# Three second-choice dispatches per step of the graph stage, and the first expert tiles prepared one group earlier

## What was changed

The number of second-choice dispatches in a step falls from 4 to 3, in steps 3 to 16; 42 of 64 are then done in the steps. The other 22 stand between the expert tiles from tile 6 on, two in every five tiles, the last one ahead of tile 58's write. On DVE, `copy_block` for tiles 0 and 1 and `norm_slots` for tiles 0 to 3 move from behind the last step's `place_rows` to ahead of it, and `second_norm` of the last group follows `place_rows` directly.

```diff
--- before.py
+++ after.py
@@ -177,7 +177,8 @@
 
         LAST_GATE, LAST_RANKS = 2, 4
 
-        LATE_SECOND = G - 2
+        SECONDS_FROM = 3
+        SECONDS_LEFT = 3 * (G + 1 - SECONDS_FROM)
         TURN_BANK, Y_BANK, FH_BANKS = 5, X2_BANK, 3
 
         x_loaded = [sem(f"x_loaded{g}") for g in range(G)]
@@ -392,6 +393,9 @@
                     rows[k], bass.IndirectOffsetOnAxis(row_idx[:, g, j * TOP_K + k:j * TOP_K + k + 1], 0),
                     payload[:, g * JT + j, 0:WID], None).then_inc(signal, 16)
 
+            def second(n):
+                dispatch(n // JT, n % JT, 1)
+
             def write_tile(i):
                 r = i % RING
                 pool.wait_ge(y_ready, i + 1)
@@ -415,9 +419,8 @@
                 if live(s - 2):
                     dispatch(s - 2, 0, 0)
                     dispatch(s - 2, 1, 0)
-                if live(s - 3) and s - 3 < LATE_SECOND:
-                    dispatch(s - 3, 0, 1)
-                    dispatch(s - 3, 1, 1)
+                if s >= SECONDS_FROM:
+                    second(3 * (s - SECONDS_FROM))
                 for g in STATS_AT.get(s, ()):
                     pow_ln1(g)
                 if live(s + 2):
@@ -425,18 +428,19 @@
                 if live(s - 2):
                     dispatch(s - 2, 2, 0)
                     dispatch(s - 2, 3, 0)
-                if live(s - 3) and s - 3 < LATE_SECOND:
-                    dispatch(s - 3, 2, 1)
-                    dispatch(s - 3, 3, 1)
-
+                if s >= SECONDS_FROM:
+                    second(3 * (s - SECONDS_FROM) + 1)
+                    second(3 * (s - SECONDS_FROM) + 2)
 
             for i in range(NT):
-                if i == LAST_RANKS + 1:
+                late = i - (LAST_RANKS + 2)
+                if late == -1:
                     for j in range(JT):
                         dispatch(G - 1, j, 0)
-                n = (i - LAST_RANKS - 4) // 3
-                if i % 3 == (LAST_RANKS + 4) % 3 and 0 <= n < (G - LATE_SECOND) * JT:
-                    dispatch(LATE_SECOND + n // JT, n % JT, 1)
+
+                n = SECONDS_LEFT + late // 5 * 2 + (late % 5 == 2)
+                if late >= 0 and late % 5 in (0, 2) and n < G * JT:
+                    second(n)
                 if i == TILES:
 
                     for q in range(RING):
@@ -934,6 +938,17 @@
                                               ALU.min, ALU.mult))
                 dve.tensor_scalar(row_tab[:], tile_row[:], float(DUMMY), None, ALU.min).then_inc(tables_ready, 1)
 
+            def copy_block(i, at):
+                after(dve, y_done, i - BLOCKS + 1)
+                dve.tensor_copy(block_w[:, i % BLOCKS, :], experts[:, bass.ds(at, OW2)]).then_inc(block_ready, 1)
+
+            def norm_slots(i):
+                dve.wait_ge(slots_loaded[i % RING], 16 * (i // RING + 1))
+                after(dve, slots_turned, i - AHEAD)
+                row = slot_rows[:, i % RING, :]
+                dve.tensor_scalar(slot_n[:, i % (AHEAD + 1), :], row[:, X2:WID], row[:, MEAN:MEAN + 1], row[:, RSTD:RSTD + 1],
+                                  ALU.subtract, ALU.mult).then_inc(slots_normed, 1)
+
             eps = Chain(dve, eps_chain)
             eps.link(dve.memset(adj_blocks[:], 0.0))
             for s in range(-4, G):
@@ -961,21 +976,16 @@
                     place_adj(s + 4)
                 if live(s + 2):
                     mean_square(s + 2)
+                if s == G - 1:
+
+                    copy_block(0, expert_of(dve, 0))
+                    copy_block(1, expert_of(dve, 1))
+                    for i in range(AHEAD):
+                        norm_slots(i)
                 if live(s - 1):
                     place_rows(s - 1)
                 if s == EARLY_GROUPS:
                     early_table()
-
-            def copy_block(i, at):
-                after(dve, y_done, i - BLOCKS + 1)
-                dve.tensor_copy(block_w[:, i % BLOCKS, :], experts[:, bass.ds(at, OW2)]).then_inc(block_ready, 1)
-
-            def norm_slots(i):
-                dve.wait_ge(slots_loaded[i % RING], 16 * (i // RING + 1))
-                after(dve, slots_turned, i - AHEAD)
-                row = slot_rows[:, i % RING, :]
-                dve.tensor_scalar(slot_n[:, i % (AHEAD + 1), :], row[:, X2:WID], row[:, MEAN:MEAN + 1], row[:, RSTD:RSTD + 1],
-                                  ALU.subtract, ALU.mult).then_inc(slots_normed, 1)
 
             def finish(i):
                 r, k = i % RING, i // TILES
@@ -993,12 +1003,8 @@
                     m = dve.tensor_scalar(y_out[:, r, :], y_bias[:, i % 2, :], weight, None, ALU.mult)
                 m.then_inc(y_ready, 1)
 
-            copy_block(0, expert_of(dve, 0))
-            copy_block(1, expert_of(dve, 1))
+            second_norm(G - 1)
             at = expert_of(dve, 2)
-            for i in range(AHEAD):
-                norm_slots(i)
-            second_norm(G - 1)
             for i in range(NT):
                 if i + AHEAD < NT:
                     norm_slots(i + AHEAD)
```

## What the kernel has to compute

```python
def _L0_gnn_ref(x, adjacency, epsilon, W1, b1, rms_weight, W2, b2):
    neighbor_sum = jnp.einsum('bnm,bmd->bnd', adjacency, x)      # 128 graphs of 64 nodes
    agg = epsilon * x + neighbor_sum
    h = jnp.einsum('bnd,dh->bnh', agg, W1) + b1                  # 128 -> 512
    h = jax.nn.silu(_rmsnorm(h, rms_weight))
    return jnp.einsum('bnh,hd->bnd', h, W2) + b2
def _L0_ffn_ref(x, Wg, bg, W1, b1, W2, b2):
    gate_logits = xf @ Wg + bg
    top_w, top_i = jax.lax.top_k(gate_logits, 2)
    top_w = jax.nn.softmax(top_w, axis=-1)
...
    for e in range(8):
        h = jax.nn.gelu(xf @ W1[e] + b1[e], approximate=False)
        out = out + w_dense[:, e:e + 1] * (h @ W2[e] + b2[e])
x = x + _L0_gnn_ref(_layernorm(x, axis=-1), adj, ...)
x = x + _L0_ffn_ref(_layernorm(x, axis=-1), ...)
```

## Baseline

| what | value |
|---|---|
| median of three runs | 526.97 us |
| the profiled execution's own time | 527.95 us |
| its span | 526.1 us |
| PE busy | 476.7 us (91%) |
| POOL busy | 364.5 us (69%), 334 instructions |
| DVE busy | 348.6 us (66%) |
| ACT busy | 262.2 us (50%) |
| chain that ended last | POOL 19%, issue 6% of the span |

### Profiler output for the unedited kernel

The page is one execution under the profiler, slowest core; times in us unless marked ns, Lnnn a source line. Parts: engine busy times, 40 slices in busy tenths (PEclk is TensorE's granted clock), DMA queues, the critical chain, the costliest instruction groups (busy, mean ns, idle before and its releaser), DMA issues. The chain is left out here.

```text
span 526.1 us, 14004 instructions
## 1 busy us (share of the span) xinstructions
PE 476.7 (91%) x3693; PEld 424.3 (81%) x3693; DVE 348.6 (66%) x1486; ACT 262.2 (50%) x812; POOL 364.5 (69%) x334
## 2 busy tenths in 40 slices
PE   3597899999999998958799999999999999999990
PEld 2473667777777776748799999999999999999990
DVE  5748787666666666655867766666666666666651
ACT  1122233222222222415577777777777777777770
POOL 2423368888888887777777765555568888888884
PEclk9886999999999999978999999999999999999996
DMA  7991012222222221223344332222235555555430
GB/s 249 372 294 31 31 53 73 73 72 78 63 68 62 68 78 43 68 64 79 96 109 113 106 97 77 66 72 70 57 53 67 71 73 72 71 72 71 57 35 2
DMA packets 54577, 45.03 MB, mean 86 GB/s; under 512 B 9521, under 2 KB 46039, under 8 KB 54502
## 3 DMA queue, kind: packets, MB, share of 16 engines
q1 hardware_dynamic: 36480, 26.11, 18.3%
q0 software_dynamic: 16592, 17.13, 16.7%
q10 hardware_dynamic: 1430, 0.88, 0.5%
HBM read 25.75 MB, written 19.25 MB: 86 GB/s over the span
## 5 line engine op out<-in xcount | busy, mean ns | idle before, releaser
L703 ACT ACTIVATE gelu_t<-ps,block_w 128x128 f32<-128x128 f32 x568 | 162.7, 369 | 38.3 <-PE ps L605 38.3
L605 PE MATMUL ps<-slot_t,block_w 128*128 128x128 f32 x1136 | 152.3, 278 | 4.2 <-ACT slot_t L697 4.1
L391 POOL DMA_INDIRECT dispatched_rows<-payload,row_idx x128 | 128.7, 1006 | 36.0 <-issue 33.1
L620 PE MATMUL ps<-experts,gelu_t 128*128 x1136 | 151.5, 277 | 0.5 <-ACT gelu_t L703 0.5
L605 PEld LDWEIGHTS ps<-slot_t,block_w 128*128 128x128 f32 x1136 | 139.8, 194 | 5.4 <-ACT slot_t L697 5.4
L620 PEld LDWEIGHTS ps<-experts,gelu_t 128*128 128x128 f32 x1136 | 139.1, 193 | 1.0 <-issue 0.9
L403 POOL DMA_INDIRECT out_y<-y_out,slot_rows x71 | 112.8, 1588 | 23.7 <-issue 21.3
L400 POOL DMA_INDIRECT out_y<-y_out,slot_rows x71 | 70.7, 996 | 46.0 <-DVE y_out L990 36.9
L983 DVE TENSOR_TENSOR y_bias<-ps,block_w 128x128 f32<-128x128 f32 x142 | 41.5, 292 | 85.2 <-PE ps L620 84.2
L971 DVE COPY block_w<-experts 128x644 f32 x142 | 70.7, 498 | 1.4 <-issue 1.2
L530 PE MATMUL ps<-w2e,hidden 128*128 128x136 f32 x512 | 67.1, 279 | 0.0
(11 more groups left out here) (135 smaller groups left out, 447.8 us busy)
## 6 DMA issues: line engine op xcount, KB each, us to landing
slot_rows<-dispatched_rows SPq DMA_DIRECT2D x142, 66.5 KB
xs<-in_x SPq DMA_DIRECT2D x16, 256.0 KB, 7.4
xs_t<-in_x_t SPq DMA_DIRECT2D x16, 256.0 KB, 3.1
experts<-in_f_w SPq DMA_DIRECT2D x16, 256.0 KB, 5.1
out_y<-y_out,slot_rows POOLq DMA_INDIRECT x142, 3.3
adj_in<-in_adj_t SPq DMA_DIRECT2D x16, 128.0 KB, 5.0
dispatched_rows<-payload,row_idx POOLq DMA_INDIRECT x128, 2.4
dispatched_rows<-pad_rows SPq DMA_DIRECT2D x18, 66.5 KB
```

Source lines behind the costliest of these rows:

```text
L391: pool.indirect_dma_start(rows[k], bass.IndirectOffsetOnAxis(row_idx[:, g, j * TOP_K + k:j * TOP_K + k + 1], 0), payload[:, g * JT + j, 0: ...
L605: mm = pe.matmul(bank((2 * i + c // 2) % FH_BANKS, c % 2 * SLOTS, SLOTS), block_w[:, i % BLOCKS, c * P:(c + 1) * P], slot_t[:, i % 2, :], ...
L620: mm = pe.matmul(bank(Y_BANK + i % 2, 0, P), gelu_t[:, i % 2, c, :], experts[:, bass.ds(at + (OW2 + c * P), P)], start=(c == 0), stop=(c = ...
L703: act.activation(gelu_t[:, i % 2, c, :], ps[:, (2 * i + c // 2) % FH_BANKS, c % 2 * SLOTS:(c % 2 + 1) * SLOTS], ACT.Gelu, bias=block_w[:, ...
```

## Forecast, written ahead of the run

POOL filled the 12.19 us graph step; relieved, PE and DVE would set it. Gains of 3.3, 2.08, 3.2 and about 3 us summed to 11.5, with 1.5 taken off: 517 us, range 510.5 to 523.5.

## Measured

The kernel now needs 1.5% less time.

The changed kernel takes 519.73 us (median of 4 runs, 518.84 to 520.35) against 527.25 us beside it: a ratio of 0.9852, 95% interval 0.9821 to 0.9884. The profiled execution took 518.84 us with a span of 516.9 us.

What follows compares the result with a forecast made beforehand.

Steps and rivals of the forecast that it cites:

- POOL's lateness in the steps: Graph-stage steps: PE's wait for prod, 0.33 us a step, goes; 0.3 us for some 11 steps, 3.3 us.
- The wait of 2.08 us for the choices of the last but one group: Turn to the expert stage: these choices should come before PE wants them, and 2.08 us of waiting go.
- The preparation: Turn to the expert stage: first tiles' rows normalised earlier; of 4.18 us for slot_n about 1 stays, gaining 3.2.
- The clock: Turn to the expert stage: clock averaged 0.68 of full speed; if the gap is short, about 3 of 15 us return.
- The 14 moved dispatches: First 71 tiles: about 17 us of added POOL work barely fits; 1.5 us taken off for lag at tile 71.
- The way to the other side: Expert stage: POOL enters late, whole 17 us go to the end, less 11 gained: 533 us; chance of slower 0.05.

## Review

### Why the prediction was right, and where its sum was off

The change makes the kernel 7.5 us faster (519.73 against 527.25 us). The main cause is that POOL, which ran without a pause through the steps of the graph stage and fell behind, has one indirect dispatch less per step: PE no longer waits for it in the steps and reaches the prefix of the last but one group (the first matmul of its row numbering) 4.55 us sooner in the profiles. With POOL's half of the change alone the kernel took 520.33 us, 7.0 us less than before, with DVE's half alone 525.47 us, 1.9 us less. Not all of the 7.0 us is this cause: in the profiles 1.84 us of the gain come at the very end, where POOL's closing drain became shorter.

**POOL's lateness in the steps: right in kind, counted in too many steps.** I held that only what PE waits for POOL's late power would come back (the wait for prod, 0.33 us in the step that I read), not the 1.22 us of a dispatch, and counted it in some 11 steps, 3.3 us. In the trace of before this wait stands in six steps only, from 131 us on: up to there POOL, at 12.4 us a step, was still falling behind PE, which took 12.0. These six became 0.4 us shorter each, 2.31 us together. With two dispatches fewer per step the steps stayed at 12.0 us: PE and DVE set them now. The wait of 2.08 us for the choices of the last but one group went as forecast; PE's stretch up to that group became 2.23 us shorter.

**The preparation: right direction, 1.8 us instead of 3.2.** Of PE's wait of 4.18 us for the first tiles' rows I let 1 us stay, and 2.38 stayed. In the last two steps, which are shorter (8.8 and 8.4 us), POOL is late again: DVE waits 2.40 us for its power just before the preparation. With the preparation moved into that wait, PE's wait for the rows went and the kernel took 517.49 us.

**The clock: mis-sized.** I read 3 us from a granted clock of 0.68 in the 15 us at the turn. PE turns filled into the idle time of the kernel before kept the clock there at 2.4 GHz and gained 1.7 us (0.5 to 2.6); in the profiles the first row turn came 6.34 us earlier and the ninth tile's first layer 8.04, and 8.04 - 6.34 = 1.7 us is of the same size. PE is busy for only 8.60 of those 15 us before, so much of the stretch passes while it waits for others anyhow. Nor is the term certain: with the same code at the turn and only the first tiles' table (early_table) built elsewhere, a wait of 2.68 us for the rows was followed by 1.2 GHz (2.08 us for the first tile's first eight matmuls, 1.16 in the changed kernel). In the step in which DVE builds that table, the same wait of 2.28 us lowered the clock in one execution and not in another. The Trainium skill, "TensorE: Matmul & The Clock Gate", section "What's actually happening", says of a kernel's start that the same kernel can differ from run to run in how many matmuls run at the lower clock; the traces here show the like in mid-kernel, with 15.64 and 13.96 us for one step.

**The 14 moved dispatches: they fit.** I took 1.5 us off for POOL work left over when the second choices begin. POOL's lag is worked off by about 356 us, and the first add comes 7.32 us earlier. PE had gained 8.04 us; nearly all of the 0.7 us that are lost lie in POOL's wait for the last first-choice writes to land, 3.05 us (2.41 before). That is no fixed price of the new list: in the seven profiles with this list the wait was 2.41 to 2.42 us in four and 3.03 to 3.33 us in three. The Trainium skill, "DMA: Bandwidth & Descriptors", section "Anatomy of one DMA — SWDGE (gpsimd) path", puts about 2 us of fixed cost on a DMA and most of it on the receipt of the write; the wait here agrees in kind. The way to the other side that I named, a list that does not fit, is real: with 36 left instead of 22 the kernel took 537.36 us.

**What the sum lacked.** Of the 7.5 us, about 1.84, as the profiles show them, come after POOL's last add has begun. This tail, up to the end of the span, is 8.48 to 8.49 us in the profiles of the three kernels that have POOL's list of before, and 6.60 to 6.67 us in all seven with the changed list. It has nothing to do with the waits that I argued from. So the terms forecast at 10 us (3.3, 2.08, 3.2 and 3, less 1.5) brought about 5.7 in the medians, and that the median came within 2.7 us of the 517 us forecast is in part luck: a term that was not in the sum helped. What in POOL's list sets the length of its closing drain stays open.

### What to carry to other kernels

Where an in-order engine has no pause in a loop, taking one instruction out of it is worth what the next engine was waiting, not what the instruction costs: 0.4 us for a dispatch of about 1.22 here, only in the six steps in which PE waited, and nothing for the second one. One step's row does not say in how many steps the wait stands; the starts of all steps do. Before moving the work elsewhere, work out the new place's rate against its room: seven POOL instructions in five tiles fitted (519.73 us), eight did not (537.36 us). And put preparation and once-only work into a wait that the trace already shows: two such moves brought this kernel to 515.67 us, and 514.99 us with one more edit that did not stand out from it.

### What the runs showed of the hardware

The length of POOL's closing drain goes with its earlier list of software DMAs, by an amount that matters. Behind the landing of the last add it lasted 5.3 us in the kernel before, 3.4 us with the change, and 1.7 us (515.1 + 6.67 - 520.1, one run) in the kernel before with 8 dispatches moved by a few tiles; all three end with the same 71 adds. Why is open. And one wait of PE, 2.28 us long in the same code, lowered the clock in one execution (two matmuls of 512 columns took 1.56 us behind it) and not in another (1.10 us); in the kernel before it lasts 2.49 us there, and the clock stayed (1.10 us).
